# Mixing layer 1's map after chunk 0's products, and normalising the last node tiles inside the rest loop

**Profiler page.** How to read it: one execution, slowest core, us unless ns; L and a number is a source line. 1 busy time by engine, 2 the same in 40 slices (tenths; PEclk the granted TensorE clock), 3 DMA queues, 4 the chain that set the end, 5 groups by cost and what they waited for, 6 DMA issues and landing times. The chain is left out here.

```text
span 3906.6 us, 77034 instructions
## 1 busy us (share of the span) xinstructions
PE 3581.8 (92%) x17882; PEld 2342.9 (60%) x17883; DVE 2628.7 (67%) x5368; ACT 899.4 (23%) x2109; POOL 2857.9 (73%) x3029
## 2 busy tenths in 40 slices
PE   5999899899999998999986999999999999999998
PEld 4656555565555655565554666666666666666665
DVE  3776666666666666666657776776767767667665
ACT  1122122121221221221223222222222222222222
POOL 3777777777777777777746777777777777777775
PEclk7989899998899889899987999999999999999999
DMA  8545444344443444444422333333333333333333
GB/s 260 153 140 152 137 110 107 103 111 106 111 110 99 111 111 107 106 107 107 112 77 73 102 99 94 98 95 97 98 94 99 95 98 99 95 98 98 94 96 86
DMA packets 336334, 424.34 MB, mean 109 GB/s; under 512 B 69584, under 2 KB 255904, under 8 KB 336032
## 3 DMA queue, kind: packets, MB, share of 16 engines
q0 software_dynamic: 145376, 249.86, 26.7%
q1 hardware_dynamic: 163312, 135.71, 11.6%
q10 hardware_dynamic: 27600, 38.33, 2.9%
HBM read 338.58 MB, written 85.03 MB: 108 GB/s over the span
## 5 line engine op out<-in xcount | busy, mean ns | idle before, releaser
L562 POOL DMA_INDIRECT gathered<-src_table,edge_src x1563 | 1477.9, 946 | 512.1 <-issue 473.4
L562 POOL DMA_INDIRECT gathered<-x_table,edge_src x1451 | 1373.0, 946 | 491.3 <-issue 440.8
L680 PE MATMUL window<-product,spread 128*128 128x320 f32 x3150 | 1025.0, 483 | 4.4 <-DVE spread L1021 3.3
L680 PEld LDWEIGHTS window<-product,spread 128*128 128x128 f32 x3150 | 648.5, 212 | 460.3 <-issue 249.0
L999 DVE TENSOR_TENSOR product<-w_banks,gathered 128x256 f32<-128x256 f32 (+1 forms) x896 | 344.1, 384 | 333.2 <-DMA gathered<-src_table,edge_src 314.6
L740 PE MATMUL fetch_bank_even<-row_parts,match 128*128 128x480 bf16 x2695 | 564.5, 367 | 0.4
L740 PE MATMUL fetch_bank_odd<-row_parts,match 128*128 128x480 bf16 x2695 | 563.8, 366 | 0.0
L662 PE MATMUL w_banks<-fc,hidden 64*128 64x192 f32 x3136 | 390.8, 352 | 159.2 <-DVE spread L1021 135.6
L680 PE MATMUL window<-gathered,spread 128*128 128x160 f32 x2924 | 451.1, 306 | 74.0 <-DMA gathered<-x_table,edge_src 38.8
L680 PEld LDWEIGHTS window<-gathered,spread 128*128 128x128 f32 x2924 | 418.7, 193 | 136.2 <-issue 110.1
L1004 DVE TENSOR_TENSOR product<-w_banks,gathered 128x192 f32<-128x192 f32 x1568 | 489.6, 348 | 0.0
(11 more groups left out here) (144 smaller groups left out, 2395.8 us busy)
## 6 DMA issues: line engine op xcount, KB each, us to landing
slab<-total SPq DMA_DIRECT2D x452, 80.0 KB
total<-slab SPq DMA_DIRECT2D x450, 80.0 KB
sums<-total SPq DMA_DIRECT2D x98, 320.0 KB
gathered<-src_table,edge_src POOLq DMA_INDIRECT x1563
gathered<-x_table,edge_src POOLq DMA_INDIRECT x1451
total<-zeros ACTq DMA_DIRECT2D x55, 320.0 KB
total<-zeros SPq DMA_DIRECT2D x45, 320.0 KB
radial<-in_radial ACTq DMA_DIRECT2D x224, 32.0 KB
```

The source lines that it names most:

```text
L562: pool.indirect_dma_start(place, None, table, bass.IndirectOffsetOnAxis(keep["src"][0:rows, t:t + 1], axis=0),).then_inc(rows_in[h], 16)
L680: mm = pe.matmul(window[:, 0:width], spread[:, h % 2, k, :], row, start=(k == 0), stop=row is rows[-1][1])
```

**Timings so far.**

| | before |
|---|---|
| median of 3 runs | 3909.53 us (3908.55 to 3911.64) |
| profiled execution, its time / its span | 3908.42 us / 3906.6 us |
| busy: PE, DVE, ACT, POOL | 92%, 67%, 23%, 73% |
| gathers (L562): count, mean, idle before them put down to issue | 1563 + 1451 in the two layers, 946 ns, 0.30 us each |
| layer 0's gathers: first start, last start | 53.9, 2014.1 us |
| layer 1's gathers: first start, last start | 2064.6, 3880.9 us |
| layer 1: first window added (L1036) / gather of chunk 4 starts | 2092.61 for 0.32 / 2100.74 us |
| ScalarE table loads, all 1283 ns | 110 at L900, 49 at L879, 48 at L791, 2 others |

**Task.**

```python
# layer 0: weights per edge from a small network, rows gathered by src, summed by dst
w = silu(edge_scalars @ fcW1 / sqrt(8)) @ fcW2 / sqrt(64)
agg = segment_sum(edge_feat(w, f[edge_src], edge_attr), edge_dst)      # then W2, W3, cos/sin
x = layernorm(x + L0(x))
# layer 1: the same sum without weights, then one linear map (W1..W5 times Ws, Wv)
m_agg = segment_sum(messages(x[src], edge_attr), dst)
x = layernorm(x + relu(m_agg @ map1))
```

**Modification.** VectorE scales the mixed map after chunk 0's products and spread, not ahead of them. TensorE's wait for it stays where it was in the order of its work. ScalarE takes one square root of a zero at the start of layer 1, into a column that is overwritten later. At the end of layer 0 ScalarE normalises and stores the pending row ahead of the rest loop and each rest row inside it, where all of them came behind the wait for TensorE's last join.

```diff
 mix_maps():
                 mm.then_inc(mixed, 1)
-                pe.wait_ge(mix_taken, 1)
 ...
                 mix_maps()
+                pe.wait_ge(mix_taken, 1)
 ScalarE, layer 1:
+                nc.scalar.activation(norm[:, 1:2], keep["zeros"][:, 0:1], ACT.Sqrt)
                 act.wait_ge(names_made, 1)
                 copy_name(0)
 ScalarE, end of layer 0:
             if_begun(act, begun, done, take_results)
-            over_rest(act, begun, turn_out, take_results)
+            if_begun(act, begun, stored, close_row)
+            over_rest(act, begun, turn_out, take_results, close_row)
             act.wait_ge(transposed, NT + 2)
-            over_rest(act, stored, close_row)
             take_rows(slice(NT, NT + 1))
             norm_row(NT)
             store_row(NT)
 VectorE, start of a layer:
             if weighted:
-                take_mix()
                 weigh(0, 0, 0)
             first_spread(0, 0)
+            if weighted:
+                take_mix()
```

**Estimate beforehand.** GpSimd's gather issue, one every 1.25 us, was taken to bound both layers; 3909.5 - 4.9 (layer 0's start) - 6.1 (its end), with layer 1 unchanged, gave 3898.5 us, range 3894.5 to 3903.0.

**Outcome.** Change in run time: -0.25%.

The changed kernel takes 3899.53 us in the median of 12 runs (3897.80 to 3900.25), the kernel before 3909.02 us in 12 runs beside them. The ratio is 0.9975, with a 95% interval of 0.9966 to 0.9984, so the kernel is 9.5 us faster. The profiled execution took 3900.17 us, its span is 3898.3 us.

A forecast was written before the change was run, and what follows sets the result against it.

The forecast's parts named there:

- the stall at chunk 4 of layer 0: Layer 0's start: chunk 4's first gather waited 7.67 us, 7.37 beyond the usual 0.30, for chunk 0's spread behind the mix.
- The start of layer 0: GpSimd's gather stream in layer 0 gains about 3.1 + 2.06 - 0.27 = 4.9 us of the 7.37 us stall.
- chunk 2 then becomes the limit: Layer 0's start: chunk 2's spread had 2.06 us of slack that can be used up; 0.27 us of release is lost.
- its own two times, 97.8 and 94.5 us: Layer 0's start: TensorE ends chunk 1's weights near 94.5 instead of 97.8, so later chunks come some 3.1 us sooner.
- It keeps it to the layer's end: Layer 0: the gather stream keeps its 4.9 us gain to the end, as the slack of later chunks is larger.
- The end of layer 0: Seam to layer 1: ScalarE takes the joined rows near 2050.6 instead of 2056.74, so layer 1 starts 6.1 us sooner.
- Layer 1: Layer 1: the square root delays the copies by up to 1.28 + 0.2 us, absorbed; vanishing table loads lie off the path.
- GpSimd's slack: Layer 1's start: GpSimd has 7.8 us of slack against the first window, so the square root's delay is absorbed.

The follow-up runs named there:

- the last comparison: Against the kernel before (3917.55 us): only the pending row normalised ahead of the loop, 3912.20 us, 0.9987; the changed kernel without the square root, 3905.99 us, 0.9972.

**Why the prediction held, and which term of it was off.**

The forecast was 3898.5 us, 11.0 us of gain, within 3894.5 to 3903.0. Measured were 3899.5 us and 9.5 us, with an interval of the ratio that spans 6.3 to 13.3 us.

The main cause is that GpSimd's stream of gathers, one every 1.25 us, paces both layers, and that the change shortens the only two places where it stood still for something avoidable: the stall at chunk 4 of layer 0, and the stretch between the layers. In the traces the first gives 4.4 us and the second 4.0 us of the span's 8.2. Moving only the scaling of the map made the kernel 4.1 us faster (ratio 0.9989, 0.9980 to 0.9998), reordering only the rows 6.9 us (0.9983, 0.9974 to 0.9992), adding only the square root changed nothing beyond its interval (0.9997, 0.9988 to 1.0006).

**The start of layer 0.** Forecast: not the whole 7.37 us of the stall but 4.9, as TensorE still waits for the scaled map before chunk 1's weights, and chunk 2 then becomes the limit. Two waits appeared, for the spreads of chunks 1 and 2, with 2.20 us together beyond the usual gap, so 5.17 us of stall were saved. The forecast took later chunks to come 3.1 us sooner, though its own two times, 97.8 and 94.5 us, are 3.3 apart; against the stream of gathers chunk 2's spread came 3.34 us sooner. With the mix itself cut from 20 products to 2 both waits vanished, so TensorE's mix is indeed what is left; it starts late, after 12.55 us in which TensorE waits for the mix's operands to land. The size varies: with only the scaling moved the stalls were 3.89 us, and with the change less its square root 3.08. The second wait was 1.1 us longer in both, because chunk 0's window took 6.66 and 6.70 us there and 5.60 in the changed kernel's trace. "It keeps it to the layer's end" missed by 0.7 us: the stream from first to last gather is 4.44 us shorter, not 5.17, since the gathers were some 0.5 ns further apart. That distance, stalls left out, was 1250.1 to 1250.2 ns in layer 0 of the kernel before and of the kernels with only the scaling or only the square root. It was 1250.7 to 1251.3 ns in the changed kernel and in the two others beside them that have the new row order. Whether this is chance or comes with the order is open.

**The end of layer 0.** Forecast: 6.1 us, as the two rows between the last join and the taking of its result fit into earlier waits. That mechanism is right and its size too: the gap from the join's end to the taking went from 6.29 us to 0.04, which is 6.25. The term that was off is what precedes it, which the forecast took as unchanged: the stretch between the layers gave 4.0 us and not 6.1. Of the difference 1.41 us is one product. In the profiled execution the last tile's map product took 3.05 us in place of 1.64, at TensorE's lower clock. The windows of the two kernels over that tile's join (first row) and the product (second row), with us, the busy times of PE, PEld, DVE, ACT and POOL, granted clock, DMA share and GB/s, first before, then after:

```profile
2037.50:2041.50 4.00, 3.03 (x11) 2.59 (x11) 0.00 (x0) 0.69 (x3) 0.00 (x0) 0.50 0.00 0
2041.50:2044.00 2.50, 1.64 (x10) 1.40 (x10) 0.00 (x0) 1.35 (x7) 0.00 (x0) 1.00 0.00 0
```

```profile
2033.20:2037.20 4.00, 3.03 (x11) 2.60 (x11) 0.00 (x0) 0.70 (x3) 0.00 (x0) 0.50 0.00 0
2037.20:2040.70 3.50, 3.05 (x10) 2.65 (x10) 1.42 (x9) 1.07 (x6) 0.00 (x0) 0.50 0.00 0
```

TensorE had been idle for about 7 us before that join in both, and the join ran at 0.50 in both, which is 1.2 GHz. Before, the full 2.4 GHz was granted again when the product began; after, it was not until it had ended. By the Trainium skill, "TensorE: Matmul & The Clock Gate", Part 1, the point at which the full clock returns differs between executions of the same kernel. No two traces here are of the same kernel, but the mean granted clock of the changed kernel's 12 executions runs from 0.939 to 0.942, which agrees as far as it goes.

Whether the low clock comes with the change stays open. The product took 3.05 us in four of the five kernels that normalise the pending row ahead of the loop. In the fifth, the change without its square root, it took 1.64, and the stretch gave 6.3 us. It took 1.64 in all three that do not. These are the rows of the kernels with only the scaling moved, with only the square root added and with the mix cut to 2 products:

```profile
2037.78 1.64 PE L722 MATMUL map_bank<-map,turned 128*128 128x161 f32 x10 [1.14 <-ACT rows L800]
```

```profile
2039.73 1.64 PE L722 MATMUL map_bank<-map,turned 128*128 128x161 f32 x10 [1.14 <-ACT rows L800]
```

```profile
2034.98 3.05 PE L722 MATMUL map_bank<-map,turned 128*128 128x161 f32 x10 [1.14 <-ACT rows L797]
```

What speaks for chance is that TensorE's idle stretch ahead of the join is alike in all eight (6.6 to 7.2 us), and that the clock fell at different points of it. It fell 2.9 to 3.8 us into it in the four with 1.64 us, and at 2.3, 4.4, 4.4 and 4.8 us in the four with 3.05.

The other 0.8 us were lost between the last gather and the fetching of the last sums (21.12 us in place of 20.33), and not to the clock. One of the last windows took 7.04 us in place of 6.38, but the hidden product ahead of it 1.46 in place of 2.07, so the two together took 8.43 in place of 8.38. TensorE had already been later before that: behind VectorE's spread it resumed the weights of the chunk ahead 10.44 us before the last gather in place of 10.96, and VectorE waited 1.07 us in place of 0.82 for the last slab. Why is open.

**Layer 1.** Forecast: the square root's 1.28 + 0.2 us are absorbed by GpSimd's slack, and the table loads that vanish lie off the path. Both held by the trace. TensorE's first window started 23.37 us after the first gather in place of 22.29; the window of chunk 0 was added at 2084.86, and chunk 4's gather, which needs it, went out at 2091.43, 6.6 us later. No gather of layer 1 waited beyond the usual 0.3 us. 207 table loads of 1283 ns went away and one came, 264 us of ScalarE's time, and the kernel without the square root but with the rest of the change has the same ratio to before within the intervals, 0.9972 against 0.9975. These intervals are 7 and 9 us wide, so a cost or gain of a microsecond or two would not show in the times.

**What to carry to other kernels.**

Find the engine that issues at a steady pace and look only for the places where its pace breaks: 8 us of 3909 were to be had there, and 264 us less work on ScalarE gave nothing. When a stall is taken away, ask which next item now stands behind the same resource; its slack in the old trace says how much of the stall can be won, as far as the clock gives that item the same time again. At a seam between two stages, work that the last step does not need (here two row normalisations with a VectorE round trip) belongs into the waits ahead of it; moving a single row of it gave 4.5 us in the trace.

**What the runs showed of the hardware.**

- One ACTIVATE of a square root ahead of layer 1's loops took away all later table loads: 110, 49 and 48 of them on three lines became one. The Trainium skill, "ScalarE: Activation LUTs", in the section on table sets, says that copy and relu are in every set as filler; the trace agrees, as copies and relus run in layer 1 with the square root's table and no load between them. In the kernel before the loads stood ahead of copies (110 and 48) and of the square root (49), though with the square root's table loaded once none of these needed another. They took 1283 ns each.
- TensorE's clock moved single terms by over a microsecond from trace to trace: over eight kernels the same 14 products of chunk 0's window, some 90 to 105 us into the span, during which the clock rose to 2.4 GHz in every trace, took 5.49 to 6.70 us, and the same ten products of the last node tile, behind an idle stretch of about 7 us, took 1.64 or 3.05 us. For differences of a few microseconds one trace is not enough to size a term.
- The kernel before differed by 8.5 us between the first and the last comparison (3909.02 and 3917.55 us). No trace of it was kept beside the last. From one start to the next its gathers took 1250.2 and 1250.9 ns in the two layers of its one trace, stalls left out, and those of the two kernels traced in the last comparison 1252.5 to 1253.5 ns. Some 2.5 ns on 3,014 gathers that follow one another are 7.5 us, an estimate that covers most of it.
